# Residual addition moved from VectorE into the output projection on TensorE, with ScalarE copying the sum

**Trace summary.** How to read it: one execution, slowest core, us unless ns; L and a number is a source line. 1 busy time by engine, 2 the same in 40 slices (tenths; PEclk the granted TensorE clock), 3 DMA queues, 4 the chain that set the end, 5 groups by cost and what they waited for, 6 DMA issues and landing times.

```text
span 401.1 us, 6116 instructions
## 1 busy us (share of the span) xinstructions
PE 318.2 (79%) x1528; PEld 245.3 (61%) x1528; DVE 264.9 (66%) x689; ACT 224.2 (56%) x419; POOL 224.2 (56%) x248
## 2 busy tenths in 40 slices
PE   2488989894797586699789999999999998788100
PEld 2233667562685585587668888888888886566000
DVE  2934688967469759879466676666667667326790
ACT  1185747422404104278668787787878788545830
POOL 8435334408782766778500667666676667663350
PEclk9998999999579688989999999999999999889755
DMA  6827393606132111589657778786878774102941
GB/s 159 244 52 204 104 315 62 236 0 256 51 124 84 48 47 40 166 196 153 139 153 237 236 241 258 220 253 222 260 211 251 243 215 158 51 1 94 348 141 46
DMA packets 50792, 65.35 MB, mean 163 GB/s; under 512 B 5692, under 2 KB 38975, under 8 KB 50768
## 3 DMA queue, kind: packets, MB, share of 16 engines
q1 hardware_dynamic: 44480, 54.14, 46.8%
q0 software_dynamic: 5568, 10.58, 9.5%
q10 hardware_dynamic: 720, 0.36, 0.5%
HBM read 43.71 MB, written 23.17 MB: 167 GB/s over the span
## 4 chain that ended last, share of the span: by engine, by line
PE 46%; DVE 10%; ACT 5%; issue 3%; DVEq 0%; POOLq 0%; ACTq 0%
PE bank L1480 5%; PE bank L1478 5%; PE bank L1479 5%; PE bank L1495 5%; PE bank L1494 5%; PE bank L1493 5%; DVE x_all L1244 4%; PE bank L1461 3%; PE bank L1455 2%; PE bank L1306 1%; ACT h_hi L685 1%; PE bank L1369 1%; PE bank L1370 1%; PE bank L1371 1%; ACT h_sb L682 1%
## 5 line engine op out<-in xcount | busy, mean ns | idle before, releaser
L604 POOL DMA_INDIRECT expert_outputs<-y_sb,y_row x92 | 93.5, 1016 | 69.2 <-ACT y_sb L783 46.5
L521 POOL DMA_INDIRECT rows_by_expert<-rows,pos x64 | 66.9, 1045 | 29.3 <-issue 18.2
L799 ACT ACTIVATE h_sb<-bank,b_tile 128x512 f32<-128x512 f32 x92 | 62.0, 704 | 32.9 <-PE bank L1495 32.1
L1221 DVE TENSOR_TENSOR h_lo<-h_sb,h_hi 128x512 fp32r<-128x512 f32 x92 | 63.1, 692 | 22.2 <-ACT h_hi L801 20.6
L1478 PE MATMUL bank<-work 128*128 128x512 f32 x92 | 38.5, 418 | 0.0
L1493 PE MATMUL bank<-h_hi,work 128*128 128x512 f32 x92 | 38.3, 416 | 0.0
L1495 PE MATMUL bank<-h_hi,work 128*128 128x512 f32 x92 | 36.6, 398 | 0.0
L1480 PE MATMUL bank<-work 128*128 128x512 f32 x92 | 36.5, 397 | 0.0
L1494 PE MATMUL bank<-h_lo,work 128*128 128x512 f32 x92 | 36.5, 397 | 0.0
L1479 PE MATMUL bank<-work 128*128 128x512 f32 x92 | 36.4, 396 | 0.0
L682 ACT ACTIVATE h_sb<-bank,sb_sb 128x512 f32<-128x512 f32 x32 | 21.8, 694 | 24.2 <-PE bank L1359 21.4
(11 more groups left out here) (186 smaller groups left out, 718.3 us busy)
## 6 DMA issues: line engine op xcount, KB each, us to landing
work<-expert_weights SPq DMA_DIRECT2D x46, 512.0 KB
expert_weights<-work SPq DMA_DIRECT2D x16, 512.0 KB, 3.4
xs<-rows_by_expert SPq DMA_DIRECT2D x23, 260.0 KB, 4.1
arena<-expert_outputs SPq DMA_DIRECT2D x6, 512.0 KB, 6.4
h_sb<-ew_t SPq DMA_DIRECT2D x10, 256.0 KB, 4.3
rows_by_expert<-pad_rows SPq DMA_DIRECT2D x9, 260.0 KB
x_all<-x SPq DMA_DIRECT2D x4, 512.0 KB, 5.5
x_all<-bo POOLq DMA_DIRECT2D x4, 512.0 KB, 6.3
```

What stands on the lines that cost most here:

```text
L521: g.indirect_dma_start(xg[:, :], bass.IndirectOffsetOnAxis(ap=pos[:, c * TB + t:c * TB + t + 1], axis=0), rows[c % 2][:, t, :], None).then ...
L604: g.indirect_dma_start(yg[:, :], bass.IndirectOffsetOnAxis(ap=y_row[par][:, j:j + 1], axis=0), y_sb[par][:, j, :], None, bounds_check=last ...
L799: last = a.activation(h_sb[:, c, :], bank[UP[c]][:, :], ACT.Gelu_apprx_tanh, bias=bias)
L1221: v.tensor_tensor(h_lo[:, c, :], h_sb[:, c, :], h_hi[:, c, :].bitcast(fp32), ALU.subtract).then_inc(ph.h_lo, 1)
```

**Timings so far.**

| | before |
|---|---|
| time, median of 3 | 400.6 us |
| profiled execution, time / span | 402.82 / 401.1 us |
| TensorE (PE) busy | 318.2 us, 79% |
| VectorE (DVE) busy | 264.9 us, 66% |
| ScalarE (ACT) busy | 224.2 us, 56% |
| busy 60 to 100 us, of 40.00: PE / DVE / ACT | 32.56 / 32.04 / 16.93 us |
| busy 100 to 140 us, of 40.00: PE / DVE / ACT | 30.29 / 27.90 / 11.29 us |
| granted TensorE clock, 60 to 100 / 100 to 140 us | 0.99 / 0.71 |

**Computes.**

```python
# attention: scores, attn and out over the neighbours i-1, i, i+1
out = jnp.einsum('bshn,bsnhd->bshd', attn, vn).reshape(b, s, d)
return out @ Wo.T + bo
...
x = x + _L0_attn_ref(_layernorm(x), Wp, bp, Wq, bq, Wk, bk, Wv, bv, Wo, bo)
x = x + _L0_ffn_ref(_layernorm(x), shared_w1, ..., spec_b2)   # routing: top 2 of 8
```

**Change tried.**

`out_project` gets a fourth matmul for each tile, the identity times the tile of `x_all` in the same accumulation, and waits for `bo` before it starts. ScalarE copies the bank to `x_all` (`keep_sum`), at new places in its list; VectorE's `residual` and its eight calls are gone.

```diff
+            def keep_sum(c, *halves):
+                for j in halves:
+                    act.wait_ge(y_ready, 2 * c + j + 1)
+                    a.activation(x_all[:, c * TB + 4 * j:c * TB + 4 * j + 4, :],
+                                 bank[5 + j][:, :].rearrange("p (t d) -> p t d", d=D), ACT.Copy).then_inc(resid, 1)
...
             norm1_half(2, 1)
-            high_parts(4)
+            high_parts(1)
+            keep_sum(0, 0)
+            high_parts(3)
             exp_scores(1)
+            keep_sum(0, 1)
             evacuate(2, range(0, 2))
...
-            evacuate(3, range(0, 8))
+            evacuate(3, range(0, 3))
+            keep_sum(1, 0)
+            evacuate(3, range(3, 6))
+            keep_sum(1, 1)
+            evacuate(3, range(6, 8))
...
             probs_high(3)
+            keep_sum(2, 0, 1)
             shared_gelu(0)
             transposed2(2)
+            keep_sum(3, 0, 1)
             shared_gelu(1, (0, 1))
...
-            def residual(c, j):
-                dve.wait_ge(bo_added[c], 16)
-                dve.wait_ge(y_ready, 2 * c + j + 1)
-                part = x_all[:, c * TB + 4 * j:c * TB + 4 * j + 4, :]
-                v.tensor_tensor(part, bank[5 + j][:, :].rearrange("p (t d) -> p t d", d=D), part, ALU.add)\
-                    .then_inc(resid, 1)
...
             def out_project(c, half):
                 pe.wait_ge(weighted_v, (2 * c + half + 1) * HALF_GROUPS)
                 wait(pe, xt_lo_done, 2 * (c - 1) + half + 1 if c else 0)
+                pe.wait_ge(bo_added[c], 16)
                 for t in range(4):
+                    to = bank[5 + half][:, t * D:(t + 1) * D]
                     for n in range(NEIGH):
-                        last = m.matmul(bank[5 + half][:, t * D:(t + 1) * D],
-                                        weighted[half][:, n, t * P:(t + 1) * P], wo_sb,
-                                        start=(n == 0), stop=(n == NEIGH - 1))
+                        m.matmul(to, weighted[half][:, n, t * P:(t + 1) * P], wo_sb, start=(n == 0), stop=False)
+                    last = m.matmul(to, ident[:, :], x_all[:, c * TB + 4 * half + t, :], start=False, stop=True)
                 last.then_inc(y_ready, 1)
```

More of the change, by code:

```diff
@@ L1108, in _ @@
             weigh(0, 4, 5)
-            residual(0, 0)
             weigh(0, 6, 7)
@@ L1113, in _ @@
             softmax(1)
-            residual(0, 1)
             stats2(0, 1)
@@ L1126, in _ @@
             products(2, 1)
-            residual(1, 0)
             choose(0)
@@ L1131, in _ @@
             stats2(1, 0)
-            residual(1, 1)
             stats2(1, 1)
@@ L1149, in _ @@
             weigh(2, 6, 7)
-            residual(2, 0)
             choose(1)
@@ L1154, in _ @@
             weigh(3, 0, 1)
-            residual(2, 1)
             place(1)
@@ L1166, in _ @@
             transposed2(2, 1)
-            residual(3, 0)
             choose(2)
             stats2(3, 0)
-            residual(3, 1)
             place(2)
```

**Effect.** Change in run time: +0.59%.

The changed kernel took 403.21 us against 400.99 us before, medians of 15 runs each, 2.2 us more. The ratio over all these runs is 1.0059, 95% interval 1.0032 to 1.0085, so it is slower. Timed again later, it was slower by a ratio of 1.0066 (1.0033 to 1.0099).

What follows compares the result with a forecast made beforehand. TensorE was taken to bound the kernel up to about 94 us, mainly VectorE from about 98 to 170 us. Terms 1.4 + 0.8 - 1.2 + 0.9 - 0.6 = +1.3 us gave 401.8 us, range 399.3 to 404.0.

Steps and rivals of the forecast that it cites:

- TensorE sets the pace up to the softmax of batch 2: Up to about 94 us TensorE is nearly always busy and VectorE waits; additions removed in batches 0 and 1 return nothing.
- Four more matmuls cost 0.45 us: Full-rate price per output projection: 24 matmuls took 2.67 us, 0.111 us each, so four more cost 0.45 us.
- the early delay, forecast as 1.4 us: All four projections of batches 0 and 1 lie in busy TensorE time: plus 1.8 us, of which 1.4 is left.
- such gaps: Short TensorE gaps in batches 0 and 1, waiting for VectorE or ScalarE, take some of the added 1.8 us.
- the forecast's two prices at the lower clock: First projections of batches 2 and 3, 24 matmuls in 4.85 and 5.46 us: plus 0.8 and plus 0.9 us.
- In batch 2 the first projection costs 0.8 us and two additions give back 1.2 us: Batch 2: the projection holds VectorE up, plus 0.8; behind it VectorE runs without a gap, two additions save 1.2 us.
- In batch 3 the first projection costs 0.9 us: Batch 3: the first projection is in the chain, 5.46 us for 24 matmuls, so four more add 0.9 us.
- The strongest objection: TensorE runs the projection at 137.48 us at full rate, 3.1 us; gaps swallow most early matmuls: near 398.8 us; faster, chance 0.2.
- The second addition of batch 3 gives back 0.6 us: Batch 3: the first addition was hidden behind the router, the second was in the chain, so its removal saves 0.6 us.
- The sum of +1.3 us: All terms over the four batches: 1.4 + 0.8 - 1.2 + 0.9 - 0.6 = +1.3 us, slower.
- Nothing behind 170 us changes, so the delay arrives at the end: Behind 170 us nothing changes, so the summed delay of +1.3 us should arrive at the kernel's end.

**Why the prediction was right, and which of its terms were not.**

**The main cause.** The kernel got slower, 403.21 us against 400.99 us, because of the identity matmuls, and the traces place their price in the stretch where TensorE has no slack. From the first score matmul of batch 1 to the first softmax step of batch 2 it took 43.13 us before and 46.18 us after. With the matmuls alone, the residual left on VectorE, it took 46.12 us, and the kernel was 0.66% slower (0.36 to 0.96%). With the move to ScalarE alone, no matmuls and the input rows left out, it took 42.91 us, and the kernel was 0.55% faster (0.30 to 0.81%). So ScalarE's copies and the new waits are not the cause. What the timing does not confirm is the place: with the change made in batches 0 and 1 alone, the kernel was 0.26% slower (between 0.02% faster and 0.54% slower), though its trace had the whole early delay, 46.20 us.

**TensorE sets the pace up to the softmax of batch 2: right.** In both traces VectorE sat idle for 0.76 us before the softmax step, until a score matmul ended, and relieving VectorE of four additions shortened the stretch by only 0.2 us.

**Four more matmuls cost 0.45 us: wrong, and this is the term that was mis-sized.** The prediction took the 24 records of a projection for 24 matmuls. The code has 12; an fp32 matmul leaves two records. The price is 2.67 / 12 = 0.22 us each, 0.9 us for each projection; measured, a projection grew from 2.67 to 3.57 us. The Trainium skill, page "FP8 and Floating Point Precision", section "TensorE Precision Notes", says that true fp32 passes four times through the array; four times 128 columns at 2.4 GHz would be 0.21 us, an estimate from that page, and the trace agrees with 0.22 us. So the early delay, forecast as 1.4 us, was 3.05 us: four times 0.9, less about half a microsecond, which came back where `rank(0)` had waited for VectorE, as this row of before shows; after, that wait is gone.

```profile
77.55 0.20 PE L1336 MATMUL bank<-either,before 128*128 128x64 bf16 x1 [0.39 <-DVE either L981]
```

The forecast had allowed 0.4 us for such gaps, which was nearly right. The same count halved the forecast's two prices at the lower clock: the projections there took 4.85 and 5.46 us for 12 matmuls, so four more would cost 1.6 and 1.8 us by the same working, not 0.8 and 0.9.

**In batch 2 the first projection costs 0.8 us and two additions give back 1.2 us: wrong in both.** From the softmax step of batch 2 to the end of the first comparison in `choose(1)` took 32.89 to 32.91 us in all eight traces (of six kernels), with and without the matmuls, with and without the addition. What ends this stretch is GpSimd: VectorE's small comparison reads two SBUF operands and ended about 0.1 us after a pair of GpSimd's subtractions each time, taking 0.35 us before, 1.31 us after and 2.10 us with the move alone, where VectorE had come earliest. GpSimd's pair ended 32.8 us after the softmax step in every trace. Time saved on VectorE ahead of it became a wait for GpSimd, which was no earlier. The Trainium skill, page "SBUF — State Buffer", section "SBUF: two separate sides", describes a port pair shared by these two engines as an exclusive lock that blocks the other for a whole instruction; the traces agree with a lock, by these lengths and ends, but with the move alone the comparison began during the first of the two subtractions and ended only behind the second. Only the second addition, behind the comparison, paid: 11.65 us became 11.05 us. The projection's price was not only hidden by GpSimd: the step of VectorE that waits for TensorE there began 29.90 us after the softmax step, 30.26 us before, because all but the start of the projection now ran at the full rate (0.83 us for six records, 1.48 us at the start).

**In batch 3 the first projection costs 0.9 us: not as measured.** The stretch from the second layernorm's output in batch 2 to the start of `choose(2)`, which holds it, went from 13.44 to 13.33 us. The matmuls did cost: without them in this batch the stretch took 12.29 us (change in batches 0 and 1 alone) and 12.52 us (move alone), with them 13.25 to 13.78 us. But before, the projection ran at half rate throughout (5.46 us for 24 records); after, its last quarter ran at the full rate. The strongest objection had named this recovery of the clock, and it came in part.

**The second addition of batch 3 gives back 0.6 us: right.** The stretch that holds it, from `choose(2)` to the second layernorm's output in batch 3, went from 10.32 to 9.67 us.

**The sum of +1.3 us: right by errors that cancelled.** The forecast added up to 401.8 us, slower, within 399.3 to 404.0 us. Measured in the traces up to the first expert tile: 3.05 + 0.00 - 0.60 - 0.11 - 0.65 - 0.38 = +1.31 us; the last term, between the second layernorm of batch 3 and the first expert tile, the forecast had at nothing. The early delay was more than twice the forecast, and the 0.8 and 0.9 us feared later did not come, so it is luck that the sum came out. The timed medians differ by 2.2 us, inside the range of the forecast.

**Nothing behind 170 us changes, so the delay arrives at the end: not so in the traces.** From the first expert tile to the end it took 205.17 and 205.09 us before, 203.84 and 203.72 us after, with no change in the code there: the clock fell at different places. In the profiled executions this takes the delay away; the timed ones lost 2.2 us all the same, and no trace shows where they lost the 0.9 us beyond the sum.

**VectorE was worth relieving, but not at this price.** The additions, taken off VectorE without the matmuls, were worth 0.55%. With the matmuls in place, removing them moved the ratio of the time to before from 1.0066 to 1.0059, within the uncertainty of either; in the traces it moved the first expert tile by 0.6 us (154.00 to 153.40 us).

**What to carry to other kernels.**

Before you move work to another engine, find the stretch in which each piece falls and ask what ends that stretch: up to the first expert tile, the same change gained 1.6 us when made only in batches 2 and 3, where VectorE mostly set the pace, and its price in batches 0 and 1, where TensorE did, was 3.05 us. These are readings of traces; the timings of the two halves were not clear of no change. Count instructions in the code beside the records in the profile before you divide a time by a count. And when a stretch keeps its length to 0.02 us while the work in it changes, look for a third engine.

**What was not expected of the hardware.**

- An fp32 matmul of 128 x 128 leaves two records and takes 0.22 us at the full rate.
- A VectorE instruction with 64 elements for each partition and two operands in SBUF took up to 2.10 us (0.22 us elsewhere) while GpSimd subtracted two pairs of tiles in SBUF, and ended 0.08 to 0.10 us after GpSimd in eight traces.
- Where TensorE's clock falls to half rate, 1.2 GHz, cannot be told from the length of the wait before it. In all eight traces TensorE stood idle for 2.86 or 2.87 us at the last expert tiles. In four of them, both of the kernel before among them, the four matmul records behind it took 1.05 to 1.11 us; in the other four, both of the changed kernel among them, 0.66 to 0.69 us. A fall at the first expert tiles (granted clock 0.85 in place of 1.00 at 196 to 206 us, with the change in batches 2 and 3 alone) cost 1.58 us; with the matmuls alone (0.83) it cost 1.57 us. What decides it stays open. The Trainium skill, page "TensorE: Matmul & The Clock Gate", section "What's actually happening", says that the throttled state is the default and activity releases it; these traces do not test that, for the same idle time was followed by either level.
